# A graph layer on one core: last edges by a search over 128 chunks, b2 in seven pieces, the mask product on ScalarE

## The diff under test

Each node's last edge comes from a search. For each of 51 node positions, VectorE marks which chunks begin early enough, TensorE sums over those chunks the rise of dst against the value one chunk earlier (as a high and a low bf16 part), which gives the destinations of one chunk per node, and VectorE counts in it the edges up to the node. Three positions are done in each of loops 1 to 17. The addition of b2 is cut into seven, one behind each of the first seven slots of loop 0. The product of the projection and the mask is done by ScalarE, tile by tile, after the search.

```diff
-LOOPS_A = LOOPS * 3 // 4
+NC = NS + 1
+HB = CH // 2
+COUNT_LOOPS = NC // 3
+LOOPS_B = 1 + COUNT_LOOPS
...
+        ps_row = [ps[:, 2 * i:2 * i + 2, 0:HB] for i in range(3)]
...
         @block.sync
+            sp.dma_start(before_sb[:, :], before_pj).then_inc(edges_in, 16)
...
         @block.scalar
-            with act.Fori(1, NH // 2) as i:
-                signs(i, 0, False)
-                signs(i, 1, False)
+            act.wait_ge(p_taken, NTG)
+            act.wait_ge(count_step, 3)
+            with act.Fori(0, NT) as t:
+                nc.scalar.activation(pm[:, bass.ds(t, 1), :].rearrange("p a f -> p (a f)"),
+                                     pm[:, bass.ds(t, 1), :].rearrange("p a f -> p (a f)"),
+                                     ACT.Identity, scale=has[:, bass.ds(t, 1)]).then_inc(pm_masked, 1)
...
         @block.vector
-            nc.vector.tensor_tensor(xs[:, :, :], xs[:, :, :],
-                                    b2_b[:, :].rearrange("p (t f) -> p t f", t=1).broadcast_to([P, NT, D]),
-                                    ALU.add).then_inc(prep, 1)
...
+            nc.vector.tensor_tensor(rise[:, :], dst_sb[:, :], before_sb[:, :], ALU.subtract).then_inc(rise_step, 1)
...
+            nc.vector.tensor_copy(rise_hi[:, :], rise[:, :]).then_inc(rise_step, 1)
...
+            nc.vector.tensor_tensor(rise_lo[:, :], rise[:, :], rise_hi[:, :], ALU.subtract).then_inc(rise_step, 1)
...
+            def reach(i, m):
+                c = 3 * i - 3 + m
+                nc.vector.tensor_scalar(reached[:, m, :], tile_step[:, :], first_k[:, bass.ds(c, 1)], None,
+                                        ALU.is_ge).then_inc(reached_made, 1)
+
+            def count_row(i, m):
+                c = 3 * i - 3 + m
+                dve.wait_ge(row_made, c + 1)
+                nc.vector.tensor_scalar(below[:, :, :], ps_row[m], node_k[:, bass.ds(c, 1)], None, ALU.is_le,
+                                        ALU.add, accum_out=within[:, bass.ds(c, 1)]).then_inc(row_counted, 1)
+
+            def add_b2(g):
+                tiles = slice(g * TG, (g + 1) * TG)
+                nc.vector.tensor_tensor(xs[:, tiles, :], xs[:, tiles, :],
+                                        b2_b[:, :].rearrange("p (t f) -> p t f", t=1).broadcast_to([P, TG, D]),
+                                        ALU.add).then_inc(b2_added, 1)
+
-            def edge_loop(i, first, last=False):
+            def edge_loop(i, first, last=False, counting=False):
+                if counting:
+                    for m in range(3):
+                        reach(i, m)
...
                     maximum(G - 1)
+                    if counting and s in (2, 4, 6):
+                        count_row(i, s // 2 - 1)
+                    if first and s < NTG:
+                        add_b2(s)
...
-            with dve.Fori(1, LOOPS_A) as i:
-                edge_loop(i, False)
+            with dve.Fori(1, LOOPS_B) as i:
+                edge_loop(i, False, counting=True)
...
-            nc.vector.tensor_tensor(pm[:, :, :], pm[:, :, :],
-                                    has[:, :].rearrange("p (t a) -> p t a", a=1).broadcast_to([P, NT, D]),
-                                    ALU.mult).then_inc(count_step, 1)
...
         @block.tensor
+            def chunk_rows(i, m, first):
+                c = 3 * i - 3 + m
+                pe.wait_ge(reached_made, c + 1)
+                if not first:
+                    pe.wait_ge(row_counted, c - 2)
+                for h in range(2):
+                    nc.tensor.matmul(ps_row[m][:, h, :], reached[:, m, :], rise_hi[:, h * HB:(h + 1) * HB],
+                                     start=True, stop=False)
+                    nc.tensor.matmul(ps_row[m][:, h, :], reached[:, m, :], rise_lo[:, h * HB:(h + 1) * HB],
+                                     start=False, stop=True)
+                nc.tensor.matmul(ps_chunk[:, bass.ds(c, 1)], reached[:, m, :], one_col[:, :],
+                                 start=True, stop=True).then_inc(row_made, 1)
+
+            pe.wait_ge(p_taken, NTG)
+            for m in range(3):
+                chunk_rows(1, m, True)
+            with pe.Fori(2, LOOPS_B) as i:
+                for m in range(3):
+                    chunk_rows(i, m, False)
```

More of the change, by code:

```diff
@@ L41 @@
 HALF = SLOTS // 2
-LOOPS_A = LOOPS * 3 // 4
 NS = NT + 1
-H = 8
-NH = CH // H
+NC = NS + 1
+HB = CH // 2
+COUNT_LOOPS = NC // 3
+LOOPS_B = 1 + COUNT_LOOPS
 ROUND = 1.5 * 2.0 ** 23
@@ L58 @@
 OPS = 2 * G
-assert PER_LOOP > HS * TG and UG <= G and NT % TG == 0 and NH % 2 == 0 and NUG % 2 == 1 and NTG > 3
+assert PER_LOOP > HS * TG and UG <= G and NT % TG == 0 and NC % 3 == 0 and LOOPS_B < LOOPS - 1 and CH % 2 == 0 and HB <= 512 and NUG % 2 == 1 and NTG > 3
 def build(nc, x, src, dst, ew, Wm, bm, W1, b1, W2, b2, q_tab, m_tab, out):
@@ L75, in build @@
         dst_sb = sb("dst_sb", [P, CH], I32)
-        minus_a = sb("minus_a", [P, CH])
-        minus_b = sb("minus_b", [P, CH])
-        dst_f = sb("dst_f", [P, CH])
+        before_sb = sb("before_sb", [P, CH], I32)
+        rise = sb("rise", [P, CH])
+        rise_hi = sb("rise_hi", [P, CH], BF16)
+        rise_lo = sb("rise_lo", [P, CH], BF16)
         w_sb = sb("w_sb", [P, CH])
@@ L100, in build @@
         ones = sb("ones", [P, P])
[L101 to L107, removed]
+        one_col = sb("one_col", [P, 1], BF16)
+        node_k = sb("node_k", [P, NC])
+        first_k = sb("first_k", [P, NC])
+        reached = sb("reached", [P, 3, P], BF16)
+        below = sb("below", [P, 2, HB], BF16)
+        within = sb("within", [P, NC])
         tile_step = sb("tile_step", [P, P])
@@ L146, in build @@
         ps_p = ps[:, 0:2, :].rearrange("p b c -> p (b c)")
[L147 to L150, removed]
+        ps_row = [ps[:, 2 * i:2 * i + 2, 0:HB] for i in range(3)]
+        ps_chunk = ps[:, 7, 256:256 + NC]
+        ps_cmask = ps[:, 7, 128:128 + P]
+        ps_F = ps[:, 6, 0:P]
+        ps_C = ps[:, 6, 128:128 + P]
         ps_fix = [ps[:, i, :].rearrange("p (j f) -> p j f", f=D) for i in range(2)]
@@ L159, in build @@
         ident_zero = sem("ident_zero")
-        rows_made = sem("rows_made")
         ends_clear = sem("ends_clear")
@@ L167, in build @@
         ends_in = sem("ends_in")
-        split_made = sem("split_made")
-        signs_made = sem("signs_made")
-        signs_used = sem("signs_used")
+        rise_step = sem("rise_step")
+        reached_made = sem("reached_made")
+        row_made = sem("row_made")
+        row_counted = sem("row_counted")
+        pm_masked = sem("pm_masked")
+        b2_added = sem("b2_added")
         h_fixed = sem("h_fixed")
@@ L227, in build @@
         CONSTS = 10
+        SLICES = 7
         WEIGHTS = 7
@@ L230, in build @@
         src_pj = src.rearrange("(p j) -> p j", p=P)
-        dst_pj = dst.rearrange("(p j) -> p j", p=P)
+        dst_pj = dst[CH:CH + NE].rearrange("(p j) -> p j", p=P)
+        before_pj = dst[0:NE].rearrange("(p j) -> p j", p=P)
         @block.sync
@@ L294, in _ @@
             pool.memset(ends[:, :], -1).then_inc(ends_clear, 1)
[L295 to L301, removed]
+            pool.iota(node_k[:, :], [[1, NC]], base=-1, channel_multiplier=NT,
+                      allow_small_or_imprecise_dtypes=True).then_inc(const_made, 1)
+            pool.memset(one_col[:, :], 1.0).then_inc(const_made, 1)
             pool.memset(eps_col[:, :], EPS).then_inc(const_made, 1)
@@ L547, in _ @@
             dve.wait_ge(const_made, CONSTS)
[L549 to L552, removed]
-            nc.vector.tensor_tensor(xs[:, :, :], xs[:, :, :],
-                                    b2_b[:, :].rearrange("p (t f) -> p t f", t=1).broadcast_to([P, NT, D]),
-                                    ALU.add).then_inc(prep, 1)
-            dve.wait_ge(edges_in, 32)
+            dve.wait_ge(edges_in, 48)
             nc.vector.tensor_tensor(keep[:, 1:CH], dst_sb[:, 1:CH], dst_sb[:, 0:CH - 1],
@@ L562, in _ @@
             nc.vector.tensor_copy(ends_f[:, :], ends[:, :]).then_inc(prep, 1)
+            dve.wait_ge(prep, 1)
+            nc.vector.tensor_scalar(keep[:, 1:CH], keep[:, 1:CH], 2.0, -1.0, ALU.mult, ALU.add).then_inc(prep, 1)
             dve.wait_ge(prep, 2)
-            nc.vector.tensor_scalar(keep[:, 1:CH], keep[:, 1:CH], 2.0, -1.0, ALU.mult, ALU.add).then_inc(prep, 1)
-            dve.wait_ge(prep, 3)
             nc.vector.tensor_tensor(flag[:, 0:1], ends_f[:, 1:2], ends_f[:, 2:3], ALU.is_equal).then_inc(prep, 1)
@@ L570, in _ @@
             nc.vector.tensor_tensor(flag[:, 2:3], ends_f[:, 0:1], ends_f[:, 3:4], ALU.not_equal).then_inc(prep, 1)
-            dve.wait_ge(prep, 4)
+            dve.wait_ge(prep, 3)
             nc.vector.tensor_scalar(keep[:, 1:CH], keep[:, 1:CH], LIMIT, None, ALU.mult).then_inc(prep, 1)
-            dve.wait_ge(prep, 7)
+            dve.wait_ge(prep, 6)
             nc.vector.tensor_tensor(flag[:, 1:2], flag[:, 1:2], flag[:, 2:3], ALU.mult).then_inc(prep, 1)
```

(69 more changed lines are left out.)

## What the kernel has to compute

```python
h = relu(layernorm(x))                               # 6250 nodes x 128
# 106,250 edges, sorted by destination (dst)
msgs = h[dst] @ Wd + h[src] @ Ws + ew[:, None] * ww + bm
agg  = segment_max(msgs, dst)                        # 0 for a node without an edge
hidden = relu(h @ W1a + agg @ W1b + b1)
out  = x + hidden @ W2 + b2
```

## Where the time went without the edit

| what | value |
|---|---|
| median of 3 runs | 1183.02 us (1179.22 to 1183.5) |
| profiled execution: time, span | 1179.22 us, 1179.2 us |
| busy share of GpSimd (POOL), VectorE (DVE), ScalarE (ACT) | 74%, 48%, 41% |
| chain that ended last, by engine | POOL 66%, issue 25%, DMA 3%, DVE 3% |
| first edge gather starts, last one starts | 38.4 us, 1100.0 us |
| first gather of the last stage starts | 1107.3 us |

### One profiled run, no edit

How to read it: one execution, slowest core, us unless ns; L and a number is a source line. 1 busy time by engine, 2 the same in 40 slices (tenths; PEclk the granted TensorE clock), 3 DMA queues, 4 the chain that set the end, 5 groups by cost and what they waited for, 6 DMA issues and landing times.

```text
span 1179.2 us, 16099 instructions
## 1 busy us (share of the span) xinstructions
PE 243.7 (21%) x2353; PEld 187.7 (16%) x2353; DVE 563.3 (48%) x1968; ACT 480.7 (41%) x1733; POOL 875.7 (74%) x939
## 2 busy tenths in 40 slices
PE   7687422222222222222000000000000000000387
PEld 6455311111111111111000000000000000000255
DVE  6554444444444444444444444446444444444565
ACT  4211699999999999999000000000000000000022
POOL 6677777777777777777777777778777777777574
PEclk9655555555555555555555555555555555555599
DMA  7333333333333333333333333332333333333233
GB/s 275 121 114 105 98 105 106 107 105 107 105 96 107 105 107 105 106 99 106 104 105 106 106 103 105 100 105 87 105 100 103 105 106 106 105 101 102 76 99 100
DMA packets 72528, 127.07 MB, mean 108 GB/s; under 512 B 26289, under 2 KB 27314, under 8 KB 72514
## 3 DMA queue, kind: packets, MB, share of 16 engines
q0 software_dynamic: 28192, 57.79, 19.3%
q1 hardware_dynamic: 42624, 68.67, 16.2%
q10 hardware_dynamic: 1698, 0.46, 0.2%
HBM read 62.69 MB, written 60.95 MB: 105 GB/s over the span
## 4 chain that ended last, share of the span: by engine, by line
POOL 66%; issue 25%; DMA 3%; DVE 3%; POOLq 1%; PE 1%; DVEq 0%; ACT 0%; SPq 0%
POOL gath L334 64%; POOL gath L366 2%; DMA gath<-m_tab,last_i 1%; DMA gath<-q_tab,src_idx 1%; DVE stats L498 1%; DMA xs<-in_x_dram 1%; POOLq L345 0%; PE ps L792 0%; DMA m_tab<-runm 0%; DVE onehot L696 0%; POOLq L349 0%; DVE agg L736 0%; POOLq L346 0%; POOLq L332 0%; DVE mmax L727 0%
## 5 line engine op out<-in xcount | busy, mean ns | idle before, releaser
L334 POOL DMA_INDIRECT gath<-q_tab,src_idx x832 | 809.3, 973 | 261.9 <-issue 252.3
L632 DVE SCALAR_TENSOR_TENSOR gath<-ww_b,w_sb,gath 128x128 f32<-128x128 f32 x832 | 271.1, 346 | 538.5 <-DMA gath<-q_tab,src_idx 538.5
L461 ACT ACTIVATE a_sign<-a_row,minus_a 128x129 bf16<-128x129 f32 x832 | 325.2, 391 | 0.0
L640 DVE SCALAR_TENSOR_TENSOR runm<-runm,keep,gath 128x128 f32<-128x128 f32 x832 | 288.7, 347 | 24.9 <-DVE gath L632 0.3
L463 ACT ACTIVATE b_sign<-b_row,minus_b 128x50 bf16<-128x50 f32 x832 | 267.9, 322 | 0.0
L477 ACT COPY aggT<-ps 128x512 f32<-128x512 f32 (+1 forms) x13 | 7.3, 562 | 572.1 <-PE ps L880 572.1
L829 PE MATMUL ps<-b_sign,a_sign 128*128 128x50 bf16 x1664 | 88.5, 219 | 347.5 <-ACT b_sign L463 347.5
L829 PEld LDWEIGHTS ps<-b_sign,a_sign 128*128 128x128 bf16 x1664 | 74.7, 119 | 361.4 <-ACT b_sign L463 361.4
L846 PE MATMUL ps<-ident,runm 128*128 128x128 f32 x1 | 0.5, 476 | 540.5 <-DVE runm L640 540.5
L846 PEld LDWEIGHTS ps<-ident,runm 128*128 128x128 f32 x1 | 0.2, 183 | 540.8 <-DVE runm L640 540.8
L366 POOL DMA_INDIRECT gath<-m_tab,last_i x49 | 46.6, 952 | 21.0 <-issue 11.9
(11 more groups left out here) (93 smaller groups left out, 238.4 us busy)
## 6 DMA issues: line engine op xcount, KB each, us to landing
m_tab<-runm SPq DMA_DIRECT2D x208, 256.0 KB, 2.1
gath<-q_tab,src_idx POOLq DMA_INDIRECT x832, 2.5
xs<-in_x_dram SPq DMA_DIRECT2D x7, 448.0 KB, 8.5
hT<-runm SPq DMA_DIRECT2D x7, 448.0 KB, 3.0
q_tab<-gath SPq DMA_DIRECT2D x7, 448.0 KB, 2.6
out_dram<-xs SPq DMA_DIRECT2D x12, 256.0 KB, 2.1
src_idx<-in_src_dram SPq DMA_DIRECT2D x52, 8.0 KB
gath<-m_tab,last_i POOLq DMA_INDIRECT x49, 2.6
```

The lines of the kernel that those rows point to most:

```text
L334: pool.indirect_dma_start(gath[:, s, j, :], None, q_tab, bass.IndirectOffsetOnAxis(src_idx[:, s // HALF, s % HALF * G + j:s % HALF * G + j ...
L461: nc.scalar.activation(a_sign[:, slot, j, 0:P + 1], a_row[:, :], ACT.Sign, bias=minus_a[:, bass.ds(k, 1)])
L632: nc.vector.scalar_tensor_tensor(out=gath[:, s, j, :], in0=ww_b[:, :], scalar=w_sb[:, bass.ds(i * PER_LOOP + s * G + j, 1)], in1=gath[:, s ...
L640: nc.vector.scalar_tensor_tensor(out=runm[:, s, j, :], in0=before, scalar=keep[:, bass.ds(i * PER_LOOP + s * G + j, 1)], in1=gath[:, s, j, ...
```

## Expected

The prediction took GpSimd's chain of 832 row gathers to bound the kernel, with VectorE reaching it by holding gathers. Its terms, 5.7 + 2 - 2, gave about 6 us less: 1177 us, range 1168 to 1187.

## On the chip

The edit hardly moved the run time (+0.47%).

The changed kernel takes 1187.72 us, median of 4 runs (1187.37 to 1188.05), against 1183.05 us of the kernel before (1179.22 to 1183.5): a ratio of 1.0047, 95% interval 1.0033 to 1.0062. It is slower by about half a per cent.

What follows compares the result with a forecast made beforehand.

Steps and rivals of the forecast that it cites:

- the lead: VectorE's second loop: eight gather slots give some 40 us, just covering its wait for TensorE's last projection, copied out by 128.1 us.
- The mask: The 6.69 us mask product on VectorE stretched a gather to 6.63 us; moving it to idle ScalarE saves 5.7 us.
- b2 in pieces: b2's addition as seven pieces of about 1.0 us: most catch a gather, 4 us in all, saving 2 us.
- The search's own work on VectorE: 51 mask comparisons from SBUF lose about 2 us; 51 row counts, about 0.9 us each, read PSUM without stretching gathers.
- The forecast's way to slower: Row counts hold gathers like SBUF operations, 51 times some 0.65 us, 33 us: about 1210 us; slower by over 0.5%: 0.14.
- the wait that the forecast had dismissed: VectorE waits in its second loop for TensorE's projections, until 128.1 us; some 40 us of slot lead just covers it.
- the sum: Whole kernel: 5.7 (mask) + 2 (b2) - 2 (comparisons), about 6 us less.

## Looking back

### Why the prediction was wrong

The forecast was 1177 us and faster; measured were 1187.72 us and slower. The main cause of the outcome is one wait: a gather stood idle 12.2 us for its indices, where it usually stands 0.3. The search made VectorE wait in its second loop for TensorE, which was still at the projections; SyncE loads the next loop's indices only after VectorE has computed slot 3; and GpSimd, whose gathers are the chain, ran out of indices. With the search started two loops later the kernel took 1172.86 us, and with the indices loaded one loop further ahead 1172.19 us, against 1179.45 us of the kernel before on the same chip: ratios of 0.9948 and 0.9939, where the changed kernel has 1.0047.

- **The step that failed** was the lead. The forecast saw that VectorE would wait for the projections until about 128 us, and held that "the eight gather slots give some 40 us of lead". The slots do, but a gather also needs its indices. Their buffer holds two halves of one loop, and the load for the first half of loop 2 is issued behind the store of slot 3 of loop 1, VectorE's second loop. VectorE stopped after slot 2 of loop 1, at 104.6 us; GpSimd could go on to the end of that loop, 125.0 us: a lead of 20 us, where the slots alone would have let it go on for 12 more gathers, to about 140 us (125.0 + 12 x 1.25), a lead of some 35 us. With more index buffers and the same wait of VectorE (26.2 us) it did issue those 12, and no gather of the loops idled for more than 0.3 us. So the slots' lead covers the wait, as forecast, and was not the tighter limit.
- **The mask**: 5.7 us were forecast. The loop in which the old mask product ran fell from 46.02 to 40.51 us, 5.5 us.
- **b2 in pieces**: forecast were 4 us of hold that stays and a saving of 2. All seven pieces caught a gather, for 0.40 to 0.67 us each, 4.4 us in all; the first loop fell by 2.6 us. That was a matter of phase, as the forecast had said: with b2 in the same pieces and the sign products kept, three pieces caught a gather, for 1.5 us in all, and the first loop fell by 5.5 us (47.88 to 42.37). A piece of 1.08 us is shorter than the pace of the gathers, 1.25 us, so when it starts decides whether it holds one.
- **The search's own work on VectorE**: about 2 us were forecast for the 51 comparisons, and nothing for the 51 row counts. Neither shows a cost of that size. The comparisons lengthened one gather, by 0.05 us; with the search two loops later they lengthened eight, by 0.64 us in all. The 21 counts that were under way beside the start of a gather did not lengthen it. Loops 2 to 18, in which 16 of the 17 loops with counts lie, took 1.2 us longer than before (687.1 for 685.9 us), but they took 685.5 us with the same search and more index buffers and 687.6 us with the sign products and no search, so the 1.2 us can't be put down to the search. The forecast's way to slower, row counts that hold gathers and 1210 us, did not happen; the slowdown came in through the wait that the forecast had dismissed.
- **A later start** was not forecast: the first gather starts 1.3 us later in the changed trace (39.72 against 38.42 us). The comparison of neighbouring destinations, 1.03 us on VectorE, now runs at 27.2 us, beside GpSimd's last normalisations; one of those took 1.29 us, where the ones around it took 0.45. The three other kernels with this order have one of 1.28 to 1.29 us too, but their first gathers started at 38.49, 39.99 and 40.18 us, so what of the 1.3 us the comparison costs stays open.

The Trainium skill, page "SBUF — State Buffer", section "Who interferes with whom", says that a VectorE instruction with two SBUF inputs contends with a GpSimd instruction that reads SBUF, and that one with at most one SBUF input, outside the two-port modes, does not contend. The traces agree: a 1.08 us addition of two SBUF tensors stretched a gather to 1.60 us, and a 1.08 us count that reads PSUM left it at 0.95 us. No run took the gather's reads apart from its writes, so by which of them it was held is not shown.

Put together, the terms other than the wait came to about what was measured: the kernels in which no gather waits for it are 6.6 and 7.3 us under the kernel before (1179.45 - 1172.86 and - 1172.19), where the sum had said 6. For the mask that was right in size and mechanism; that the rest fits so well is in part luck, as the comparisons cost less than forecast, the later start was missing and the saving on b2 changes with its phase. The sign turned on one missing term of 11.9 us, the idle time of that gather (12.2 - 0.3).

### What to carry to other kernels

When work is added to an engine that feeds a bottleneck, follow its longest new wait through every queue that feeds the bottleneck, not the largest buffer alone: the lead is that of the shortest one, here two half-loop index buffers and not eight data slots. A producer shared in program order (TensorE, first projections, then search rows) hands its backlog to whoever waits for its next product. And where a long operation holds another engine, moving it to an engine that doesn't hold won 5.5 us of 5.7 here. Cutting it up won between 1.8 us (6.2 - 4.4) and 4.7 us (6.2 - 1.5) of 6.2, for the same code: that depends on whether the pieces fall between the starts of the held operations.

### What the runs showed of the hardware

Whether VectorE holds a GpSimd gather is not a matter of how long its operation lasts. A PSUM-reading count with an accumulator, 1.08 us over 832 elements, never held one in 21 chances, while a sum from SBUF of the same 1.08 us held one in seven chances of seven. Over the traces of the changed kernel and the three variants, the counts had 67 chances and no gather took over 0.97 us, while the sums had 18 and held the gather in all of them (a chance is a gather with the operation under way 0.12 us after its start and 0.25 us or more still to go). A sum that began 0.24 us after a gather's start left that gather at 0.94 us. The held gather ends about 0.82 us after VectorE does (54.78 + 1.60 against 54.48 + 1.08), the same as behind the 6.69 us operations of the kernel before (43.60 + 7.15 against 43.24 + 6.69): the hold begins about 0.1 us into a gather that takes 0.94 us.
